# Holding back the expert layer's results until the second chunk's first tiles are gathered, and two reorderings beside it

## The chip, the cores and the metric

The kernel runs on one core of a Trainium2 chip, as one program on its five engines. The metric is device time in microseconds (us) for one launch. Two numbers stand for it: the time of unprofiled runs, given as a median of three, and the span of one profiled execution, from its first to its last instruction, from which all rows below are read. Engines go by their names in the profile: PE is TensorE, PEld its weight loads, DVE VectorE, ACT ScalarE, POOL GpSimd, SP SyncE.

## What is computed

The input `x` has 8 sequences of 256 tokens, 128 wide. It goes through attention, an expert layer, a second attention and the same expert layer again, each with a layer norm ahead and added to `x`:

```python
x = x + attn_a(layernorm(x))   # 16 heads of 64, a bias by relative position
x = x + ffn(layernorm(x))      # 8 experts, each token goes to one
x = x + attn_b(layernorm(x))   # 16 heads, causal, keys and values from a latent
x = x + ffn(layernorm(x))

def ffn(x, Wr, br, ln_g, ln_b, W1, b1, W2, b2):
    router_probs = softmax(xt @ Wr + br)
    gates, idx = max(router_probs), argmax(router_probs)
    xn = layernorm(xt) * ln_g + ln_b
    h = relu(xn @ W1[idx] + b1[idx])      # 128 -> 512
    return (h @ W2[idx] + b2[idx]) * gates  # 512 -> 128
```

## The kernel before

Each engine's program is written out by hand, step by step, and each step is a Python function `step(s)` of that engine; semaphores tie the engines together. The kernel has two halves ("st" is 0 and 1), each an attention and an expert layer. There are `NU` = 64 attention units in a half, one for each pair of heads of each sequence. In step `s` PE makes queries and keys of unit `s` (`QK`), and later the scores (`S`), the transposes of the weights (`TR`, two banks of PSUM) and the product with the values (`PV`). DVE adds the bias and finds the maximum (`S`), takes the reciprocal of the sums (`weigh`), copies the second transposed bank out of PSUM (`TR`, the tile `pt`) and splits the output into a high and a low part (`keep`, the tile `ol`). ACT takes the exponentials and copies the first bank; POOL multiplies by the reciprocals (`weigh`, the tile `ring`).

The expert layer is laid over the end of the attention: its step `n` is step `s` minus `F0` = 65, so that `n` = 0 falls on `s` = 65, while the last units of the attention are still in work. Tokens are sorted by expert through memory. DVE works out the row of each token (`choose`, `place`, within `routes`), POOL scatters the tokens' rows to `xs_scratch` (`send`, 128 rows a transfer), and SP reads them back sorted, one tile of 128 rows a transfer (`gather`, line 1504), into the slot `n % NX` of `f_xs`, with `NX` = 12 slots. There are `NF` = 25 tiles. Tiles 0 to 11 hold tokens of the first chunk (12 of 16 blocks of tokens) alone; tiles 12 to 24 may also hold tokens of the second chunk, and are gathered after the last scatter. Tiles come in groups, for which PE transposes once: group 3 is tile 12, group 4 tiles 13 to 15, group 5 tiles 16 to 19, group 6 tiles 20 to 23, group 7 tile 24.

For each tile PE makes the transposes of its group (`XT(g)`, line 459 with `f_xs`), the first layer (`H(n)`, line 708) and the second layer (`Y(n)`, line 722); ACT copies the transposed rows (`f_xt`) and applies bias and relu (`f_ht`); DVE adds the second bias, multiplies by the gate and adds the tokens themselves (`Y`, lines 1364 and 1365, the tile `f_ys`). Then POOL scatters the tile's 128 result rows to their places (`back(n)`, line 352: to `ys_scratch` in the first half, to `out` in the second); the row numbers that it scatters by are read from the tile's slot of `f_xs`. Each finished scatter raises `d_ys[n % 8]`.

The slot of a tile is used again twelve tiles later, so SP waits for the scatter of tile `n - 12` before it gathers tile `n`:

```python
for n in range(a0, a1):
    if n >= NX:
        sp.wait_ge(d_ys[(n - NX) % NY], 16 * (st * len(range((n - NX) % NY, NF, NY)) + (n - NX) // NY + 1))
    sp.dma_start(f_xs[:, n % NX, :], xs_dram[st][bass.ds(rows[g][n - a0], 128), :]).then_inc(d_xs[g], 16)
```

SP and POOL work strictly in the order of their programs. SP gathers tiles 12 to 19 in one go, then reads the row numbers of tiles 20 to 24 and gathers those. POOL, in the step in which DVE places the last tokens (`s` = 72), first sends the last two blocks of tokens and then calls `back(5)`, the scatter of tile 5's results; from there on its program in the expert layer holds only these scatters, 5 to 24.

On PE the step `n` = 12 (`F_EACH`) starts with `XT(3)`, then `Y(10)`, then `H(12)`; the step `n` = 13 with `XT(4)`, `Y(11)`, `H(13)`; the step `n` = 14 has `H(14)`, `Y(12)` and at its end `XT(5)`.

Of the kernel before, what the change touches and what calls it, by code (L numbers as in the profile page):

```python
# [18 lines left out]
NU = 8 * NB  # L19
# [8 lines left out]
F_EACH, F_MORE = K0, K0 + NE  # L28
# [3 lines left out]
AT_ONCE = (F_EACH, F_EACH + 1)  # L32
XROWS = NE * REG + NX1 * 128
GROUPS = [(0, 4), (4, 8), (8, 12), (12, 13), (13, 16), (16, 20), (20, 24), (24, 25)]
# [34 lines left out]
F0 = NU + 1  # L69
# [4 lines left out]

LAST_POST = {"sums": 68, "a": 69, "b": 70, "c": 70, "lg": 71, "gate": 71, "d": 71, "place": 72}
N_LATE = LAST_POST["b"] - F0
POST = {"a": 14, "b": 15, "c": 16, "lg": 16, "gate": 17, "d": 18, "place": 18}
INDEX = {59: 0, 60: 1, 61: 2, 63: 3, 65: 4}
INDEX_LATE = 78

WE = 512 + 128 + 4
# [7 lines left out]
def pre_at(s, part, st):  # L89

    if s == PRE_0[part]:
        return 0 if st else None
    b = at(s, PRE[part])
    return b if b else None
# [39 lines left out]
def build(nc, t):  # L134
# [186 lines left out]
    def pool_steps(st):  # L321
        U0, B0 = NU * st, NB * st
        to_send = []

        def send():
            j, r, b = to_send.pop(0)
            c = b >= NB - 2
            if r == 0:
                pool.wait_ge(d_empty[st], FILLS)
            pool.wait_ge(p_xn, B0 + b + 1)  # L330
            if j == ROUTED[b][0]:
                pool.wait_ge(v_pos, NR * st + r + 1)
            pool.indirect_dma_start(
                xs_dram[st], bass.IndirectOffsetOnAxis(ap=posi[:, j:j + 1].bitcast(U32), axis=0), row[:, j, :], None
            ).then_inc(d_row[c], 16)

        def weigh(u):
            U = U0 + u
            ring, rs = a_ring[U % 4], a_rs[U % 4]
            pool.wait_ge(v_rs, U + 1)  # L340
            for hh in range(1 if nrm1_by_dve(u) else 2):
                for it in range(2):
                    w = 128 if st and it == 0 else 256
                    q = slice(2 * hh + it, 2 * hh + it + 1)
                    i = pool.tensor_scalar(ring[:, hh, it, 0:w], ring[:, hh, it, 0:w], rs[:, q], 1.0,  # L345
                                           ALU.mult, ALU.mult)
            i.then_inc(p_nrm, 1)

        def back(n):

            pool.wait_ge(v_fy, NF * st + n + 1)
            pool.indirect_dma_start(
                ys_dram[st], bass.IndirectOffsetOnAxis(ap=f_xs[:, n % NX, 128:129].bitcast(U32), axis=0),
                f_ys[:, n % NY, :], None, bounds_check=NT * 128 - 1, oob_is_err=False).then_inc(d_ys[n % NY], 16)

        def biases(u):

            if u in (2, 4):
                pool.wait_ge(d_T[u // 2], 16)
            v, e = biased(u)  # L360
            setup(pool.tensor_copy(e, v[:, :, 255:256].rearrange("p a b -> p (a b)")))
            pool.tensor_tensor(v, over_keys(e), v, ALU.subtract).then_inc(p_T, 1)

        def step(s):
            n = s - F0
            if 3 <= s < NU + 3:
                weigh(s - 3)
            if st == 0 and s in (1, 3, 5):
                biases(s + 1)
            if (b := pre_at(s + 1 if st and s < 0 else s - 1, "a", st)) is not None and (b or s < 0):  # L370
                pool_pow(rstd, half[:, 0:2], v_var0, p_pow0, B0 + b + 1)
            if (b := at(s, 13)) is not None and b < NB - 1:
                pool_pow(r2, half[:, 0:4], v_var1, p_pow1, B0 + b + 1)
            if s == LAST_POST["sums"]:
                pool_pow(r2, half[:, 0:4], v_var1, p_pow1, B0 + NB)
            if (b := post_at(s, "a")) is not None:
                pool.wait_ge(v_xn, B0 + b + 1)
                if B0 + b == 0:
                    pool.wait_ge(d_ln, 48)
                xx = xn[:, 2 * b:2 * b + 2, :]  # L380
                pool.tensor_tensor(xx, xx, bc2(lng), ALU.mult).then_inc(p_set, 1)
                set_n[0] += 1
                pool.wait_ge(p_set, set_n[0])
                pool.tensor_tensor(xx, xx, bc2(lnb), ALU.add).then_inc(p_xn, 1)
            for _ in range(2 if s > 56 else 1):
                if to_send and s <= NU and (s % 2 == 0 or s > 56):
                    send()
            if (b := post_at(s, "place")) is not None and b in ROUTED:
                to_send.extend((j, ROUTE_NO[b], b) for j in range(*ROUTED[b]))
                while to_send and b >= NB - 2:  # L390
                    send()
            if 0 <= n - 2 < NF:
                back(n - 2)

        return step
# [87 lines left out]
    def pe_steps(st):  # L483
# [200 lines left out]
        def XT(g):  # L684
            a0, a1 = GROUPS[g]
            bank = spare(("xt", st, g), a_fx, NG * st + g + 1, 3)
            pe.wait_ge(d_xs[g], 16 * (a1 - a0) * (st + 1))
            for n in range(a0, a1):
                i = tr(bank[:, 128 * (n - a0):128 * (n - a0) + 128], f_xs[:, n % NX, 0:128])
            i.then_inc(t_fx, 1)  # L690
# [51 lines left out]
        def step(s):  # L742
            n = s - F0
            turn[:] = (7, 3) if s < 0 or s >= NU else (3, 7, 1, 2) if s % 2 else (1, 2, 3, 7)
            if 0 <= s < NU:
                QK(s)
            if st == 0 and s == 0:
                value_weights()
            for v in VALUES[st].get(s, ()):
                values(*v)  # L750
            if (b := pre_at(s, "b", st)) is not None:
                pre_b(b)
            if st and (b := pre_at(s, "c", st)) is not None:
                pre_c(b)
                if b == 0:
                    first_queries()
            if (b := at(s, 13)) is not None and b < NB - 1:
                out_2(b)
            if s < NU:
                after(s)  # L760
            if 4 <= s < NU + 4:
                TR(s - 4)
            if post_at(s, "b") == NB - 2:
                post_b(NB - 2)
            if s == max(LAST):
                out_last(*LAST[s])
            if n in AT_ONCE:
                XT(GROUP_OF[n])
                Y(n - 2)
            if n == NF - 1:  # L770
                Y(n - 2)
            if 0 <= n < NF:
                H(n)
            if (b := at(s, 12)) is not None and b < NB - 1:
                out(b)
            if s % 2 and 1 <= s < NU:
                S(s - 1)
                S(s)
            if s % 2 and 5 <= s < NU + 4:
                PV(s - 5)  # L780
                PV(s - 4)
            if s in LAST and s < max(LAST):
                out_last(*LAST[s])
            if s == LAST_POST["b"]:
                post_b(NB - 1)
            if n == F_MORE - 1:
                Y(n - 2)
                Y(n - 1)
                Y(n)
            elif 2 <= n < NF + 2 and n not in (*AT_ONCE, F_MORE, F_MORE + 1, NF - 1):  # L790
                Y(n - 2)
            for g in range(NG):
                if n == max(GROUPS[g][0] - 2, -1) and GROUPS[g][0] not in AT_ONCE:
                    XT(g)
            if s >= NU:
                after(s)
# [345 lines left out]
    def dve_steps(st):  # L1142
# [24 lines left out]
        def keep(u):  # L1167
            c = u % 8
            low(a_ol[:, c:c + 2, :].rearrange("p c n -> p (c n)"), PO[:, :],
                a_oh[:, c:c + 2, :].rearrange("p c n -> p (c n)"), a_o, (U0 + u + 2) // 2, v_o)  # L1170
# [221 lines left out]
        def step(s):  # L1392
# [7 lines left out]
                products(3)  # L1400
            if s == NU + 2:
                weigh(s - 3)
            if s % 2 == 0 and 6 <= s < LAST_KEEP:
                keep(s - 6)
            if (b := pre_at(s, "b", st)) is not None:
                pre_b(b)
            if st and (b := pre_at(s, "c", st)) is not None:
# [4 lines left out]
                extra(s)  # L1412
            if s < NU and (b := post_at(s, "a")) is not None:
                post_a(b)
            if 4 <= s < NU + 4:
                TR(s - 4)
            if s == NU + 1:
                weigh(s - 3)
                routes(s - 1)
# [9 lines left out]
            if s % 2 and 1 <= s < NU:  # L1429
                S(s - 1)  # L1430
                if (b := pre_at(s, "a2", st)) == 1:
                    pre_a2(b)
                if (b := pre_at(s, "a", st)) == 1:
                    pre_a(b)
                S(s)
            if s % 2 and 3 <= s < NU:
                weigh(s - 2)
            if (b := pre_at(s, "a", st)) is not None and b != 1:
                pre_a(b)
# [3 lines left out]
                keep(NU - 2)  # L1443
            if s == LAST_POST["sums"]:
                out_last()
            if s > NU:
                routes(s)
            if s == LAST_POST["a"]:
                post_a(NB - 1)
# [148 lines left out]
```

## Time and profile before

| what | value |
|---|---|
| unprofiled runs, median of 3 | 674.98 us (674.98 to 675.81) |
| the profiled execution, own time | 673.81 us |
| its span, first to last instruction | 672.4 us |
| PE busy | 648.0 us (96%) |
| ACT, DVE, POOL busy | 533.5, 475.9, 363.8 us |
| mean granted clock of PE | 0.999 of full speed |
| first expert layer, from its first transposes | 291 us to 357 us of the span |
| second expert layer | 604 us to the end |

A row of the timeline reads: start in us from the span's start, duration, engine, line of the kernel, operation, tiles written and read, shapes, how many instructions were merged (x8), and in brackets how long the engine sat idle ahead of it and what released it. A first layer of one tile shows as 4 matmuls in 8 records, and so does a second layer. Where a line is a helper's, as 459 and 1504, the tiles tell which step it is.

### The profile page before, as it was taken

What the parts mean: (1) busy time and instruction counts of PE and PEld (TensorE: products, weight loads), DVE (VectorE), ACT (ScalarE), POOL (GpSimd) and SP (SyncE); (2) the same over time, 40 slices, a digit from 0 to 9 for tenths busy, and PEclk for the clock granted to TensorE, in tenths of its full rate; (3) what the DMA queues carried; (4) which work ended last, traced back from release to release, by engine and by line L of the source; (5) the groups of instructions that cost most, each with busy time, mean ns of one, the idle gap of its engine ahead of it and who ended that gap; (6) DMA issues with size and microseconds to landing.
All of it is one profiled execution on the core that took longest, in us unless ns stands there. A gap on an engine that the chain in (4) does not pass through costs nothing.

```text
span 672.4 us, 17746 instructions
## 1 busy us (share of the span) xinstructions
PE 648.0 (96%) x5406; PEld 546.5 (81%) x5406; DVE 475.9 (71%) x2139; ACT 533.5 (79%) x1776; POOL 363.8 (54%) x678
## 2 busy tenths in 40 slices
PE   6999999999999999999998999999999999999997
PEld 5778887888888888779996788888888888777996
DVE  4866767776786767887755767687768776887743
ACT  3987888788897878675765989898989898976664
POOL 4654545475546654635653545465755575562655
PEclk9999999999999999999999999999999999999999
DMA  9999899994000000034321000000000000021140
GB/s 271 286 332 332 215 290 331 331 329 147 1 1 18 17 1 1 33 97 155 113 72 53 2 2 1 2 2 9 17 11 1 10 25 3 9 85 52 39 134 11
DMA packets 67468, 64.65 MB, mean 96 GB/s; under 512 B 7793, under 2 KB 63998, under 8 KB 67120
## 3 DMA queue, kind: packets, MB, share of 16 engines
q1 hardware_dynamic: 62624, 56.41, 28.4%
q0 software_dynamic: 3136, 6.34, 2.8%
q10 hardware_dynamic: 1616, 0.79, 0.5%
q8 instruction: 45, 0.74, 0.5%
q14 instruction: 47, 0.39, 0.2%
HBM read 19.93 MB, written 44.75 MB: 96 GB/s over the span
## 4 chain that ended last, share of the span: by engine, by line
PE 80%; DVE 9%; issue 4%; ACT 3%; DMA 2%; POOL 1%; SPq 0%; DVEq 0%; POOLq 0%; ACTq 0%
PE ps L459 15%; PE ps L568 14%; PE ps L605 14%; PE ps L454 10%; PE ps L456 8%; PE ps L455 8%; PE ps L722 5%; PE ps L708 4%; DVE ring L1197 2%; ACT ring L900 2%; PE ps L642 1%; DMA wkn<-in_w_qkv 1%; DMA xs_scratch<-row,posi 1%; PE ps L660 1%; DMA f_xs<-xs_scratch 1%
## 5 line engine op out<-in xcount | busy, mean ns | idle before, releaser
L345 POOL TENSOR_SCALAR ring<-ring,rs 128x256 f32<-128x256 f32 (+1 forms) x500 | 218.4, 454 | 217.4 <-DVE rs L1208 217.0
L900 ACT ACTIVATE ring<-ring,mn 128x256 f32<-128x256 f32 (+1 forms) x512 | 243.3, 488 | 0.0
L459 PE MATMUL ps<-ident,ring 128*128 128x128 f32 x896 | 121.4, 275 | 4.2 <-POOL ring L345 2.0
L568 PE MATMUL ps<-qk 64*128 64x256 f32 (+1 forms) x1024 | 115.3, 364 | 0.8 <-DVE mn L1197 0.6
L605 PE MATMUL ps<-pt,v 128*64 128x256 f32 (+1 forms) x1024 | 111.9, 359 | 1.4 <-DVE pt L1224 0.6
L459 PEld LDWEIGHTS ps<-ident,ring 128*128 128x128 f32 x896 | 102.1, 142 | 11.2 <-POOL ring L345 3.5
L900 ACT ACTIVATION_READ_ACCUMULATOR ring<-ring,mn 128x1 f32 x512 | 104.0, 203 | 0.0
L605 PEld LDWEIGHTS ps<-pt,v 128*64 128x64 f32 x1024 | 65.6, 136 | 45.8 <-issue 14.8
L568 PEld LDWEIGHTS ps<-qk 64*128 64x128 f32 x1024 | 82.6, 187 | 18.9 <-issue 10.2
L868 ACT COPY qk<-ps 128x512 f32<-128x512 f32 x128 | 74.8, 584 | 24.9 <-PE ps L456 23.5
L1197 DVE CUSTOM_DVE_ANT_0 ring<-ps,cm 128x128 f32<-128x128 f32 (+1 forms) x256 | 73.6, 350 | 4.3 <-PE ps L568 4.3
L1226 DVE COPY pt<-ps 128x512 f32<-128x512 f32 x64 | 44.1, 689 | 35.1 <-PE ps L459 35.1
L454 PE MATMUL ps<-xth,wqkh 128*128 128x256 f32 x192 | 65.5, 341 | 0.0
L949 ACT ACTIVATE f_ht<-ps,f_w 128x128 f32<-128x128 f32 x136 | 38.6, 373 | 23.6 <-PE ps L708 23.6
L1197 DVE CUSTOM_DVE_ANT_0 ring<-ps,T 128x256 f32<-128x256 f32 x136 | 55.5, 417 | 0.0
L456 PE MATMUL ps<-xtl,wqkh 128*128 128x256 f32 x192 | 54.4, 283 | 0.0
L455 PE MATMUL ps<-xth,wqkl 128*128 128x256 f32 x192 | 54.1, 282 | 0.0
L722 PE MATMUL ps<-w,f_ht 128*128 (+1 forms) x400 | 52.9, 277 | 0.9 <-ACT f_ht L949 0.9
L822 ACT ACTIVATE oh<-ps 128x512 fp32r<-128x512 f32 x64 | 38.3, 599 | 18.9 <-PE ps L605 18.8
L454 PEld LDWEIGHTS ps<-xth,wqkh 128*128 128x128 f32 x192 | 36.4, 190 | 19.0 <-issue 17.5
L722 PEld LDWEIGHTS ps<-w,f_ht 128*128 128x128 f32 x400 | 48.3, 192 | 2.4 <-issue 2.0
L1197 DVE CUSTOM_DVE_ANT_1 ring<-ps,T 128x256 f32<-128x256 f32 x120 | 50.0, 417 | 0.2 <-PE ps L568 0.2
(211 smaller groups left out, 1341.5 us busy)
## 6 DMA issues: line engine op xcount, KB each, us to landing
xs_scratch<-padt SPq DMA_DIRECT2D x16, 2064.0 KB, 19.6
f_xs<-xs_scratch SPq DMA_DIRECT2D x50, 129.0 KB, 2.4
w<-in_W SPq DMA_DIRECT2D x16, 256.0 KB, 6.0
xs_scratch<-padt SPq DMA_DIRECT2D x2, 1677.0 KB, 19.7
T<-in_bias SPq DMA_DIRECT2D x2, 512.0 KB, 7.7
T<-in_bias SPq DMA_DIRECT2D x1, 1024.0 KB, 10.6
bu<-in_w_kv_up SPq DMA_DIRECT2D x1, 1024.0 KB, 7.6
row<-in_x SPq DMA_DIRECT2D x1, 768.0 KB, 12.5
```

The source lines that it names most:

```text
L345: i = pool.tensor_scalar(ring[:, hh, it, 0:w], ring[:, hh, it, 0:w], rs[:, q], 1.0, ALU.mult, ALU.mult)
L454: pe.matmul(out, ah, bh, start=first, stop=False)
L455: pe.matmul(out, al, bh, start=False, stop=False)
L456: return pe.matmul(out, ah, bl, start=False, stop=last)
L459: return pe.transpose(out, src, ident[:, :])
L568: i = pe.matmul(PS[u % 2][hh][:, 256 * it:256 * it + w], qk[rows, 128 * it:128 * it + 128], qk[rows, 256:256 + w], start=True, stop=True)
L605: i = pe.matmul(PO[64 * hh:64 * hh + 64, col + lo:col + 256], a_v[b % 2][:, jt, 128 * c + 64 * hh:128 * c + 64 * hh + 64], a_pt[(U0 + u) % ...
L722: i = pe.matmul(y_bank(n)[:, 0:128], f_ht[n % 3][:, 128 * f:128 * f + 128], w2[:, bass.ds(e * 4 + f, 1), :].rearrange("p a n -> p (a n)"), ...
L868: act.copy(a_qk[(U0 + u) % 2][:, :], PT_[:, :]).then_inc(a_t, 1)
L900: i = act.activation(ring[:, hh, it, 0:w], ring[:, hh, it, 0:w], ACT.Exp, bias=mn[:, q], scale=-1.0, accum_out=sm[:, q])
L1197: i = dve.tensor_tensor_reduce(ring[:, hh, it, 0:w], bank[:, 256 * it:256 * it + w], table(st, 2 * c + hh, it), 1.0, BIG, ALU.add, ALU.min ...
L1226: i = dve.tensor_copy(pt[:, 1, :], PP[1][:, :])
```

## The change

- POOL: ahead of `back(HOLD)`, `HOLD` being 72 - 65 - 2 = 5, it waits until groups 3 and 4 (tiles 12 to 15) have been gathered. So from tile 5 on no result is sent while these tiles are on their way. This holds in both halves.
- PE: in the step `n` = 12 the second layer `Y(10)` stands ahead of the transposes `XT(3)`.
- DVE, at the end of each attention: the copy `TR(60)` stands ahead of `keep(58)` and of part 3 of `index`; the reciprocal of unit 59 stands ahead of `S(61)`; and `place` of the block pair 12, 13 (`routes(66)`) moves from the end of step 66 into step 67, behind two copies of expert weights and the copy `TR(63)`.

```diff
+HOLD = LAST_POST["place"] - F0 - 2
-INDEX = {59: 0, 60: 1, 61: 2, 63: 3, 65: 4}
+INDEX = {59: 0, 60: 1, 61: 2, 65: 4}
...
         def back(n):
+            if n == HOLD:
+                for m in AT_ONCE:
+                    g = GROUP_OF[m]
+                    pool.wait_ge(d_xs[g], 16 * (GROUPS[g][1] - GROUPS[g][0]) * (st + 1))
             pool.wait_ge(v_fy, NF * st + n + 1)
...
             if n in AT_ONCE:
+                if n == F_EACH:
+                    Y(n - 2)
                 XT(GROUP_OF[n])
-                Y(n - 2)
+                if n > F_EACH:
+                    Y(n - 2)
...
+            if s == NU:
+                TR(s - 4)
             if s % 2 == 0 and 6 <= s < LAST_KEEP:
                 keep(s - 6)
+            if s == NU:
+                index(3)
...
-            if 4 <= s < NU + 4:
+            if 4 <= s < NU + 4 and s != NU:
                 TR(s - 4)
+            if s == NU + 3:
+                routes(s - 1)
...
+                if s == NU - 3:
+                    weigh(s - 2)
                 S(s)
-            if s % 2 and 3 <= s < NU:
+            if s % 2 and 3 <= s < NU and s != NU - 3:
                 weigh(s - 2)
...
-            if s > NU:
+            if s > NU and s != NU + 2:
                 routes(s)
```

POOL at the end of the first half's attention, before: the two scatters of the last tokens to `xs_scratch`, then the results.

```order
L381 TENSOR_TENSOR row<-row,lng 128x2x128 [waits v_xn]
L384 TENSOR_TENSOR row<-row,lnb 128x2x128 [waits p_set]
L352 DMA ys_scratch<-f_ys,f_xs 2048x128 [waits v_fy] x3
L333 DMA xs_scratch<-row,posi 18048x258 [waits v_pos,p_xn]
L333 DMA xs_scratch<-row,posi 18048x258 [waits p_xn]
L352 DMA ys_scratch<-f_ys,f_xs 2048x128 [waits v_fy] x17
```

The same stretch of POOL in the changed kernel.

```order
L387 TENSOR_TENSOR row<-row,lng 128x2x128 [waits v_xn]
L390 TENSOR_TENSOR row<-row,lnb 128x2x128 [waits p_set]
L358 DMA ys_scratch<-f_ys,f_xs 2048x128 [waits v_fy] x3
L335 DMA xs_scratch<-row,posi 18048x258 [waits v_pos,p_xn]
L335 DMA xs_scratch<-row,posi 18048x258 [waits p_xn]
L358 DMA ys_scratch<-f_ys,f_xs 2048x128 [waits v_fy,d_xs4,d_xs3]
L358 DMA ys_scratch<-f_ys,f_xs 2048x128 [waits v_fy] x16
```

No row has changed its place; the first of the 17 results, tile 5's, now also waits for the gathers of groups 3 and 4, and 16 stand behind it.

DVE in steps 66 and 67 of the first half, before: the copy `TR(62)`, `place` of blocks 12 and 13 (the rows from `bas` to `posi`), two copies of expert weights and the copy `TR(63)`.

```order
L1226 COPY pt<-ps 128x512 [waits t_pv,t_tr]
L1114 COPY bas<-run 128x8
L1118 TENSOR_REDUCE row<-f_sub 128x2 [waits a_ge,v_c]
L1119 RECIPROCAL row<-row 128x2 [waits v_c]
L1122 TENSOR_TENSOR bas<-cnt,bas 128x8 [waits a_cnt,v_c]
...
L1129 CAST posi<-posf 128x2 [waits v_used]
L1357 ISA
L1357 COPY f_w<-w 128x644
...
L1226 COPY pt<-ps 128x512 [waits t_pv,t_tr]
L1076 TENSOR_TENSOR ol<-ps,oh 128x512 [waits a_o]
```

The same stretch of DVE in the changed kernel.

```order
L1235 COPY pt<-ps 128x512 [waits t_pv,t_tr]
L1366 ISA
L1366 COPY f_w<-w 128x644
...
L1235 COPY pt<-ps 128x512 [waits t_pv,t_tr]
L1123 COPY bas<-run 128x8
L1127 TENSOR_REDUCE row<-f_sub 128x2 [waits a_ge,v_c]
L1128 RECIPROCAL row<-row 128x2 [waits v_c]
L1131 TENSOR_TENSOR bas<-cnt,bas 128x8 [waits a_cnt,v_c]
...
L1138 CAST posi<-posf 128x2 [waits v_used]
L1085 TENSOR_TENSOR ol<-ps,oh 128x512 [waits a_o]
```

The copy `TR(63)` no longer stands behind `place` and its wait for ACT's `cnt`; `place` now stands between that copy and `keep(62)`, the row that writes `ol`.

## Rows read from the trace of the kernel before

**Rows 1.** The page's fourth part: shares of the chain that ended last, by engine.

```profile
PE 80%; DVE 9%; issue 4%; ACT 3%; DMA 2%; POOL 1%; SPq 0%; DVEq 0%; POOLq 0%; ACTq 0%
```

**Rows 2.** Timeline of PE, first expert layer: Y(9), XT(3), H(12), XT(4), XT(5).

```profile
325.92 1.06 PE L722 MATMUL ps<-w,f_ht 128*128 x8
328.17 0.30 PE L459 MATMUL ps<-ident,f_xs 128*128 128x128 f32 x1 [1.20 <-DMA f_xs<-xs_scratch]
...
329.46 1.06 PE L708 MATMUL ps<-f_xt,w 128*128 128x128 f32 x8
330.36 0.49 PE L459 MATMUL ps<-ident,f_xs 128*128 128x128 f32 x3
...
334.35 0.60 PE L459 MATMUL ps<-ident,f_xs 128*128 128x128 f32 x4
```

**Rows 3.** Waits of SP's queue, 328 to 334 us: total us, times, longest.

```profile
SPq L1504 <- DMA ys_scratch<-f_ys,f_xs: 1.5, 1, 1.5
```

**Rows 4.** Line 1504, 331 to 331.3 us (tile 19): duration in ns, start in us.

```profile
L1504 SPq DMA_DIRECT2D f_xs<-xs_scratch x1: 333/333/333, 331.1 to 331.1; - x1
```

**Rows 5.** Timeline of POOL, first expert layer: the last tokens, then results 5, 7 and 11.

```profile
323.28 0.96 POOL L333 DMA_INDIRECT xs_scratch<-row,posi  x1 [0.30 <-issue]
324.55 0.99 POOL L352 DMA_INDIRECT ys_scratch<-f_ys,f_xs  x1 [0.30 <-issue]
...
327.13 0.98 POOL L352 DMA_INDIRECT ys_scratch<-f_ys,f_xs  x1 [0.30 <-issue]
...
333.23 0.98 POOL L352 DMA_INDIRECT ys_scratch<-f_ys,f_xs  x1 [0.90 <-DVE f_ys L1365]
```

**Rows 6.** Timeline of DVE: the instruction that released the last of these results.

```profile
332.11 0.35 DVE L1365 SCALAR_TENSOR_TENSOR f_ys<-f_ys,f_xs 128x128 f32<-128x128 f32 x1
```

**Rows 7.** Line 1504, the gather of tile 15, first expert layer: issue and landing.

```profile
L1504 SPq DMA_DIRECT2D f_xs<-xs_scratch x1: 333/333/333, 327.5 to 327.5; - x1
...
DMA to landing us min/median/max: 2.4/2.4/2.4
```

**Rows 8.** The same in the second expert layer.

```profile
L1504 SPq DMA_DIRECT2D f_xs<-xs_scratch x1: 332/332/332, 639.5 to 639.5; - x1
...
DMA to landing us min/median/max: 2.8/2.8/2.8
```

**Rows 9.** Line 352, result of tile 3, issued at 318.4 us: issue to landing.

```profile
DMA to landing us min/median/max: 2.3/2.3/2.3
```

**Rows 10.** Timeline of PE, second expert layer: XT(4) and XT(5).

```profile
642.37 0.52 PE L459 MATMUL ps<-ident,f_xs 128*128 128x128 f32 x3
...
646.39 0.60 PE L459 MATMUL ps<-ident,f_xs 128*128 128x128 f32 x4
```

**Rows 11.** Timeline of PE: PV(63) in the first and in the second half.

```profile
305.60 1.08 PE L605 MATMUL ps<-pt,v 128*64 128x256 f32 x8 [0.28 <-DVE pt L1226]
617.83 0.87 PE L605 MATMUL ps<-pt,v 128*64 128x256 f32 x8 [0.64 <-DVE pt L1224]
```

**Rows 12.** Timeline of DVE: place of blocks 12 and 13, at its wait for ACT.

```profile
302.82 0.17 DVE L1122 TENSOR_TENSOR bas<-cnt,bas 128x8 f32<-128x8 f32 x1 [1.27 <-ACT cnt L923]
```

**Rows 13.** Timeline of PE: second banks of TR(59) and TR(61), first half.

```profile
285.54 0.66 PE L459 MATMUL ps<-ident,ring 128*128 128x128 f32 x4 [0.33 <-DVE pt L1226]
293.38 0.66 PE L459 MATMUL ps<-ident,ring 128*128 128x128 f32 x4 [0.56 <-DVE pt L1226]
```

**Rows 14.** Timeline of ACT: the copy that H(0) waits for.

```profile
293.31 0.57 ACT L941 COPY f_xt<-ps 128x512 f32<-128x512 f32 x1
```

**Rows 15.** Stretches at the end: us, busy time of engines, granted clock, DMA share, GB/s.

```profile
668.00:671.00 3.00, 0.76 (x7) 0.57 (x6) 0.64 (x2) 0.00 (x0) 1.97 (x3) 1.00 0.02 0
...
671.40:672.40 1.00, 0.00 (x0) 0.00 (x0) 0.00 (x0) 0.00 (x0) 0.00 (x0) 0.50 0.02 1
```

**Rows 16.** Chain that ended last: the gather of tile 12, start and length.

```profile
325.94 2.10 DMA f_xs<-xs_scratch
```

**Rows 17.** Line 1504, first gather of the second half, no result in flight.

```profile
DMA to landing us min/median/max: 2.1/2.1/2.1
```

## The prediction

> **What bounds the kernel now.** I read the chain of work that ended last first, then PE's timeline at the places that the diff touches, then the queues that feed them. PE holds four fifths of the chain [rows 1], so whatever makes PE wait at a place where it has no other work moves the end by as much. In the expert layer such a place is tile 12. PE ends `Y(9)` and sits idle 1.20 us at `XT(3)`, until tile 12 is gathered; `Y(10)`, which was ready, runs only behind it. `XT(4)` starts at 330.36 and `XT(5)` at 334.35, neither with a wait [rows 2]; in the second half these stand at 642.37 and 646.39 [rows 10].
>
> The row that decides the case is on SP. Ahead of the gather of tile 19 it waited 1.5 us for a result's scatter [rows 3] and issued it at 331.1 [rows 4]. By the code this is the result of tile 7, whose slot of `f_xs` tile 19 takes: POOL started that scatter at 327.13 [rows 5], so it was done about 3.9 us later. Tile 19 belongs to group 5, so `XT(5)` needs it. With a landing of 2.1 to 2.4 us it is in at about 333.4, some 0.9 us ahead of `XT(5)`. That is all the slack there is, and the change holds back exactly this scatter.
>
> **The hold on POOL.** Tiles 12 to 15 do not wait for any held result: by their slots they need results 0 to 3, which go out before. So the hold ends, and it ends when tile 15 has landed. Then results 5, 6 and 7 go out, 1.29 us apart (324.55 and, two later, 327.13 [rows 5]), and tiles 17, 18 and 19 each wait for one of them. Step by step for the first half, all 0.3 us earlier because of DVE's reordering (below):
> - tile 15 is issued at 327.5 - 0.3 = 327.2 and lands 2.4 us later [rows 7]: 329.6;
> - POOL starts result 5. From a release to the start of such a scatter took 0.77 us: DVE's row ends at 332.46 [rows 6], POOL's starts at 333.23 [rows 5]. With the two added waits 0.8: 330.4;
> - result 7 starts 2 x 1.29 later, at 333.0, and lands 2.3 us after that [rows 9], since no gathers crowd it as they did before: 335.3;
> - tile 19 is issued at 335.4 and lands 2.3 us later (between rows 7 and 16): 337.7; `XT(5)` follows at about 337.75.
>
> Before, it stood at 334.35: **3.4 us later**. In the second half tile 15 is issued at 639.5 - 0.65 = 638.85 and I take the same 2.4 us, as its 2.8 [rows 8] came with results beside it: landed 641.25, result 5 at 642.05, result 7 at 644.65, landed 646.95, tile 19 at 647.05 and landed 649.35, `XT(5)` at 649.4 instead of 646.39: **3.0 us later**. Behind `XT(5)` on PE stand `H(15)`, `Y(13)` and all the rest of the layer, in order; nothing overtakes. ACT and DVE have no work of their own there that could end last, so the delay goes to the end in full.
>
> Bounds: each gather lands in 2.1 to 2.8 us [rows 16, 8], twice in this sum, and the result in 2.3 (alone) to 3.9 (crowded). That gives 2.9 to 5.8 us in the first half and 2.5 to 5.4 in the second. I take the values above, since behind the hold neither kind of transfer is crowded.
>
> **What the hold buys.** With no result in flight tile 12 should land sooner. It landed 2.10 us after its issue with results in flight [rows 16], and the first gather of the second half, with none, took 2.1 us too [rows 17]. So 0 for tile 12, and up to 0.4 us for tile 15 (2.8 against 2.4), which is counted above. The Trainium skill, page "DMA: Bandwidth & Descriptors", section "Issuing engines are not separate DMA queues", says that transfers started by any engine run on the same 16 DMA engines and interleave; by that, fewer results in flight should speed the gathers, and it is the rule for this edit. Rows 16 and 17 show nothing of it for one tile.
>
> **`Y(10)` ahead of `XT(3)`.** `Y(10)` takes 0.9 us (one layer of a tile, as `H(12)` from 329.46 to 330.36 [rows 2]) and now fills most of the 1.20 us of idle time. `H(12)` then waits for ACT's copy only, and `XT(4)` for tile 15, in at 329.6: it starts at about 329.7 instead of 330.36, 0.65 us earlier, and in the second half 1.0 earlier (641.4 against 642.37). All of it ends at `XT(5)`, which waits for tile 19 whatever came before. So the gain is 0 on the path, and makes PE's idle time longer: from about 333.7 (334.35 less 0.65) to 337.75, or 4 us, and 4 us in the second half too.
>
> **DVE's reordering.** `PV(63)` waits 0.28 us in the first half and 0.64 in the second for the copy `TR(63)` [rows 11], which stood behind `place` and its wait of 1.27 us for ACT [rows 12]. Now the copy comes as soon as PE has transposed, and both waits go. `place` ends about 2 us later, so the scatters of blocks 12 and 13 go out about 2 us later; they are needed only for tile 12, some 18 us on, and POOL is idle there, so 0. The other two moves bring nothing: the second bank of `TR(59)` waits for a copy [rows 13] ahead of which DVE has as much to do as before; the second bank of `TR(61)` comes 0.56 us sooner [rows 13], but `H(0)` behind it needs ACT's copy, which ends at 293.88 [rows 14], the time at which it starts now. The waits of `PV(63)` are **0.3 and 0.65 us** earlier, and are in the sum above already, as the whole chain to tile 15 moves with them.
>
> **The clock.** PE waits 4 us at `XT(5)`, where the longest wait in the rows here is 1.20. The end of the trace shows what follows: the last matmul ends at 668.76 (0.76 us busy in the stretch from 668), the granted clock still is 1.00 up to 671, and 0.50, the lower level of 1.2 GHz, from 671.4 on [rows 15]. That is 2.6 us of idle time, and the new waits are longer. So I expect `XT(5)` and what follows to start at the lower level. How long it lasts no row shows. At half speed each us of PE's work takes one more. The shortest is the stretch that is seen, 1.06 us, which costs 0.5; one tile's two layers, 1.79 us of work, would cost 1.8; two tiles 3.6. I take 1.2 us for each half, between the first two; **2.4 us** in all, bounds 0 and 7.2. The Trainium skill, page "TensorE: Matmul & The Clock Gate", section "Part 1: The HAM clock gate", states that idling is what lowers this clock and that it comes back only after work at the lower level; row 15 agrees on the fall, and no row here shows the return.
>
> **The sum.** 673.8 (the profiled execution's own time; its span is 672.4) + 3.4 + 3.0 + 2.4 = 682.6 us. The median of the unprofiled runs is 1.2 us above that execution, which would make it 683.8; I take 683.0.
>
> **The rivals.**
> - *The clock stays up.* Then the two waits alone count: 673.8 + 6.4 = 680.2. For it: the clock fell only at the end, in one place. Against: the idle time there was shorter than here.
> - *A second wait, at `XT(6)`.* Tile 23 needs result 11, and results 8 to 11 run on behind the hold, 1.29 us apart: started at 338.2 and landed at 340.5, tile 23 in by 342.9, while `XT(6)` comes four tiles of 1.8 us behind `XT(5)`, at 345. It would decide if POOL took over 1.8 us a result, as it does only where it waits for DVE. Then about 2 us more in each half, 687.
> - *Faster: the gathers get the DMA engines to themselves.* Then they land so early that the hold ends in time. Price: `XT(4)`'s 0.65 and 1.0 us and the waits of `PV(63)`, 0.95, so 671.2. It decides at the landing of result 7: by 331.9 at the latest (334.35 less a gather). But result 7 follows tile 15's landing by 0.8 + 2.6 + 2.3 = 5.7 us, so tile 15 would have to land at 326.2, before it is even issued.
> - *No difference:* the hold costs about 1 us a half, as much as the reorderings give back, 674.5. That needs result 7 three us earlier than worked out, that is POOL sending results at once, as if it did not wait.
>
> **How the numbers follow.** The forecast, both waits and at least one fall of the clock: 0.68, 683.0. The clock stays up: 0.18, 680.2. A second wait: 0.05, 687. Faster: 0.05. No difference: 0.04. The range takes in the forecast and the case without a fall: from the lower bounds of the waits (673.8 + 2.9 + 2.5 = 679.2, rounded up towards the medians) 679.5, up to 686.5 (waits 0.6 us longer each and one more us of low clock each). A difference under 0.2%, 1.4 us, is about what can't be told from no change. Slower by more than that: 0.91; within: 0.04; faster: 0.05.
>
> **What would show it.** In the changed kernel's trace: no idle time ahead of `XT(3)` above 0.5 us; result 5 started only at about 330, straight after tile 15; SP waiting over 1 us each for results 5 and 7; a wait of about 4 us ahead of `XT(5)` put down to the gather, in both halves; a stretch of granted clock under 1.00 behind it; no wait ahead of `PV(63)`. If `XT(5)` starts without a wait, the sum is wrong from its first step, and if result 7's scatter is seen before tile 15's landing, the hold is not where I read it.

## The result and the profile after

The changed kernel takes 687.47 us (median of 8 executions, 685.76 to 689.06), the kernel before in the same comparison 674.98 us (median of 8): a ratio of 1.0192, 95% interval 1.0175 to 1.0209. By the medians that is 12.5 us slower. The forecast was 8 us slower, and its range ended at 686.5. The profiled execution of the changed kernel has a span of 687.0 us, 14.6 us more than that of before.

The timeline of PE after, in the first expert layer (start, duration, engine, line, operation, tiles, idle time ahead and releaser):

```profile
329.56 0.30 PE L465 MATMUL ps<-ident,f_xs 128*128 128x128 f32 x1 [0.26 <-DMA f_xs<-xs_scratch]
...
331.71 0.52 PE L465 MATMUL ps<-ident,f_xs 128*128 128x128 f32 x3 [0.34 <-DMA f_xs<-xs_scratch]
...
334.84 1.06 PE L728 MATMUL ps<-w,f_ht 128*128 128x128 f32 x8
339.57 1.09 PE L465 MATMUL ps<-ident,f_xs 128*128 128x128 f32 x4 [3.67 <-DMA f_xs<-xs_scratch]
340.45 1.91 PE L714 MATMUL ps<-f_xt,w 128*128 128x128 f32 x8
342.16 1.44 PE L728 MATMUL ps<-w,f_ht 128*128 128x128 f32 x8
343.43 1.06 PE L714 MATMUL ps<-f_xt,w 128*128 128x128 f32 x8
```

The rows are `XT(3)`, `XT(4)`, `Y(12)`, `XT(5)`, `H(15)`, `Y(13)`, `H(16)`; against them stand [rows 2]. `XT(3)` waits 0.26 us instead of 1.20. `XT(5)`, which waited for nothing, waits 3.67 us for a gather. `H(15)` behind it takes 1.91 us where `H(16)` takes 1.06: PE runs slowly there. `XT(6)` follows at 348.79 without a wait (668.55 in the second half), so the second wait that the prediction names as a rival did not come.

The same in the second half, `Y(12)` to `Y(13)`; against it stand [rows 10]:

```profile
653.15 1.06 PE L728 MATMUL ps<-w,f_ht 128*128 128x128 f32 x8
658.34 1.09 PE L465 MATMUL ps<-ident,f_xs 128*128 128x128 f32 x4 [4.13 <-DMA f_xs<-xs_scratch]
659.22 1.91 PE L714 MATMUL ps<-f_xt,w 128*128 128x128 f32 x8
660.92 1.91 PE L728 MATMUL ps<-w,f_ht 128*128 128x128 f32 x8
```

The timeline of POOL after, first half (the last scatter of tokens, then results 5, 6 and 7), against [rows 5]:

```profile
324.74 0.96 POOL L335 DMA_INDIRECT xs_scratch<-row,posi  x1 [0.30 <-issue]
332.41 0.99 POOL L358 DMA_INDIRECT ys_scratch<-f_ys,f_xs  x1 [6.71 <-issue]
333.71 1.00 POOL L358 DMA_INDIRECT ys_scratch<-f_ys,f_xs  x1 [0.30 <-issue]
335.01 0.98 POOL L358 DMA_INDIRECT ys_scratch<-f_ys,f_xs  x1 [0.30 <-issue]
```

POOL stands idle for 6.71 us ahead of result 5 and starts result 7 at 335.01 instead of 327.13. The waits of SP's queue from 328 to 340 us (in total, times, longest):

```profile
SPq L1521 <- DMA ys_scratch<-f_ys,f_xs: 7.3, 4, 4.9
```

Line 1521 for the one gather of tile 19, issue and landing:

```profile
L1521 SPq DMA_DIRECT2D f_xs<-xs_scratch x1: 333/333/333, 337.4 to 337.4; - x1
...
DMA to landing us min/median/max: 2.0/2.0/2.0
```

SP waits 7.3 us for results where it waited 1.5 [rows 3], issues tile 19 at 337.4 instead of 331.1 [rows 4], and `XT(5)` starts straight after its landing.

Stretches of the changed kernel (us from the start; length; busy time of PE, PEld, DVE, ACT, POOL with instructions; granted clock; DMA share; GB/s). The places are `H(0)` of the first half, `XT(5)`, the turn between the halves, and `XT(5)` of the second half:

```profile
292.00:295.00 3.00, 1.41 (x11) 1.12 (x11) 2.19 (x7) 3.00 (x12) 0.18 (x1) 1.00 0.37 107
295.30:298.50 3.20, 3.20 (x16) 2.10 (x16) 2.89 (x16) 2.33 (x10) 1.13 (x2) 0.50 0.02 5
...
336.20:339.40 3.20, 0.00 (x0) 0.00 (x0) 1.58 (x3) 0.98 (x4) 2.50 (x3) 1.00 0.54 163
339.70:342.80 3.10, 3.10 (x16) 3.10 (x16) 0.00 (x0) 0.98 (x3) 2.21 (x3) 0.50 0.59 152
343.20:346.20 3.00, 3.00 (x29) 3.00 (x28) 1.39 (x5) 2.43 (x7) 0.98 (x1) 1.00 0.36 94
...
367.00:370.10 3.10, 2.96 (x11) 2.68 (x12) 0.01 (x1) 1.17 (x2) 0.02 (x1) 0.50 0.21 59
...
657.10:663.70 6.60, 5.36 (x26) 5.39 (x26) 0.64 (x2) 1.73 (x5) 2.94 (x3) 0.50 0.54 154
```

The column to read is the third from the right: 1.00 is the clock of 2.4 GHz, 0.50 that of 1.2 GHz. PE does 16 instructions in 3.10 us at 0.50 and 29 in 3.00 us at 1.00. The profiled execution of before had 0.50 only after its last matmul [rows 15]; after, there are four such places, and only two of them lie behind the new waits.

From the starts of the same instructions in both traces the 14.6 us are made up like this (how much later each stretch ends, less how much later it began):

| stretch | forecast, us | traces, us |
|---|---|---|
| wait at `XT(5)`, first half, from `Y(0)` on | +3.7 | +3.8 |
| wait at `XT(5)`, second half, from `Y(0)` on | +3.65 | +3.6 |
| low clock behind `XT(5)`, both halves (to `XT(6)`) | +2.4 | +1.6, +2.6 |
| low clock behind `H(0)` and at the turn | 0 | +1.1, +1.2 |
| `H(0)` starts late, both halves | 0 | +0.8, +0.5 |
| from there to `Y(0)`: the waits of `PV(63)` and beside them | -0.95 | -0.5, -1.2 |
| behind the first layer's last results; `TR(59)` of the second attention | 0 | +0.5, +0.5 |
| sum | +8.8 | +14.5 |

At the last `S` of the first half, where this count starts, the changed kernel stands 0.06 us later, which makes 14.6. That hides a loss at `TR(59)` there too: the changed kernel is 0.39 us ahead of before at the last `QK`, and 0.06 behind it at the last `S`.

### The profile page after: what moved, and what is told of

The parts are those of the page before. It is cut to its first block and busy times, and to the rows that moved or that the text cites. A ratio compares the mean times of both kernels' runs of the same rounds, so it can differ in the third digit from the quotient of the medians.

```text
span 687.0 us, 17748 instructions
## 1 busy us (share of the span) xinstructions
PE 654.0 (95%) x5406; PEld 552.8 (80%) x5406; DVE 476.9 (69%) x2139; ACT 534.5 (78%) x1776; POOL 364.6 (53%) x678
```

## The experiments

The theory: the hold delays result 7, with it tile 19 and `XT(5)`; PE's idle time costs a second time through its clock. Rivals: the reorderings cost time themselves, late results do, or any hold does.

**The reorderings without the hold.**

```diff
 def back(n):
-    if n == HOLD:
-        for m in AT_ONCE: ... pool.wait_ge(d_xs[g], ...)
```

> The changed kernel without the hold on POOL; both reorderings stay. Theory (the hold costs through the slots of tiles 17 to 19, and then through the clock): the waits of 3.8 and 3.6 us ahead of XT(5) go, with them the stretches at half clock behind them (1.65 and 2.6 us), so 687.5 - 11.7 = 675.8 us, and up to 1.4 less since Y(10) ahead of XT(3) then pays: 674.4 to 675.8. Rival (the reorderings cost most of the 12.5 us): 680 or more.

Measured: 675.42 us, ratio 1.0014 (0.9999 to 1.0029). `XT(5)` starts at 333.31 without a wait. So all but 0.4 us (by the medians, 675.02 for before beside it) or 0.9 (by the ratio) of the 12.5 us go with the hold, and the reorderings together bring nothing.

**The hold without the reorderings.**

```diff
+HOLD = LAST_POST["place"] - F0 - 2
 def back(n):
+    if n == HOLD:
+        for m in AT_ONCE: ... pool.wait_ge(d_xs[g], ...)
```

> The kernel before with the hold alone. Theory: XT(5) waits in both halves as in the changed kernel, since it waits for tile 19 whatever PE did before: 675.0 + 3.7 + 3.6 + clock (1.65 + 2.6) = 686.5, between 684.5 and 687.5. Rival (reorderings): within 3 us of 675.0.

Measured: 688.21 us, ratio 1.0214 (1.0195 to 1.0233). PE's timeline, `XT(5)` of both halves:

```profile
338.05 1.09 PE L464 MATMUL ps<-ident,f_xs 128*128 128x128 f32 x4 [3.92 <-DMA f_xs<-xs_scratch]
...
659.31 0.63 PE L464 MATMUL ps<-ident,f_xs 128*128 128x128 f32 x4 [4.14 <-DMA f_xs<-xs_scratch]
```

and three stretches of it:

```profile
336.22:343.05 6.83, 5.00 (x24) 5.03 (x25) 0.42 (x2) 2.67 (x6) 3.69 (x4) 0.50 0.43 120
366.94:370.35 3.41, 3.40 (x13) 3.10 (x14) 0.00 (x0) 1.17 (x2) 0.00 (x0) 0.50 0.27 77
660.48:663.89 3.41, 3.41 (x19) 3.41 (x18) 0.65 (x2) 1.22 (x5) 0.88 (x1) 0.50 0.56 167
```

The hold alone makes both waits and the low clock behind them: `XT(5)` to `XT(6)` takes 10.00 and 9.24 us (338.05 to 348.05, 659.31 to 668.55) where before takes 7.6, which is 4.1 us for the clock. The stretch from 366.94 is a third low one, at the turn, and not behind a new wait. The time is 0.7 us above the range that was expected.

**Three more slots.** The hold stays, but tile 19 finds a free slot and no longer needs result 7. The space comes from two tables that are put into other tiles (those lines of the edit are left out here).

```diff
-NX = 12
+NX = 15
```

> The changed kernel with 15 slots of f_xs instead of 12 (room made by keeping the causal table in the padding tile and one index table in another's place): the hold stays, but tiles 16 to 19 take the slots of tiles 1 to 4, which are sent before it. Theory (the price is the reuse of slots): result 5 still starts only at about 332, XT(5) starts without a wait, 675 to 676.5 us. Rival (late results cost in themselves, on POOL, by crowding, or at the layer's end): 680 or more.

Measured: 676.30 us, ratio 1.0022 (1.0004 to 1.004). POOL holds as before, `XT(5)` does not wait:

```profile
330.16 0.99 POOL L359 DMA_INDIRECT ys_scratch<-f_ys,f_xs  x1 [6.73 <-issue]
```

```profile
648.29 0.60 PE L468 MATMUL ps<-ident,f_xs 128*128 128x128 f32 x4
```

The first row is POOL's timeline of this kernel (result 5, held 6.73 us), the second PE's (`XT(5)` of the second half; the first half's starts at 333.49, without a wait too). Late results cost nothing in themselves; the path is the slot. 0.2% are left.

**The hold at a later tile.**

```diff
-HOLD = LAST_POST["place"] - F0 - 2
+HOLD = 8
```

> The changed kernel with the hold three results later, at tile 8: results 5 to 7, which free the slots of tiles 17 to 19, go out at once, results from 8 on wait for tile 15. Theory (reuse of slots): XT(5) starts without a wait, and the time is that of the changed kernel without the hold, 675.4, or up to 1 more where results 8 to 11 come late for tiles 20 to 23. Rival (any hold of results costs): 680 or more.

Measured: 675.44 us, ratio 1.0011 (0.999 to 1.0032), with no wait at `XT(5)` in either half; POOL holds result 8 for 3.41 us. A hold behind result 7 costs nothing that can be measured.

**Filling the wait, in the changed kernel.** 32 transposes of the identity that nobody reads, into a bank that `XT(5)` overwrites.

```diff
 def XT(g):
     bank = spare(...)
+    for f in range(32 if g == 5 else 0):
+        tr(bank[:, 0:128], ident[:, :])
     pe.wait_ge(d_xs[g], 16 * (a1 - a0) * (st + 1))
```

> The changed kernel, with 32 transposes of the identity (about 3.5 us of PE) ahead of the wait at XT(5), into the bank that XT(5) overwrites: the wait stays, PE is busy in it. Theory (the clock is a price of its own, behind the wait): no stretch of half clock behind XT(5), 687.5 - 1.65 - 2.6 = 683.2 us. Rival (the slow stretch is not caused by the idle time, or costs nothing): 687.5 or more, with the half clock still there.

Measured: 685.68 us, ratio 1.0164 (1.0134 to 1.0194). Behind `XT(5)` the clock stays at 1.00, but the gain is 1.8 us instead of 4.3, since the low stretch behind `H(0)` is there (first row) and further ones stand at 366.5 and 615.7 us:

```profile
294.95:298.10 3.15, 3.15 (x15) 2.19 (x16) 2.88 (x15) 2.49 (x10) 1.12 (x2) 0.50 0.02 5
...
341.70:344.70 3.00, 3.00 (x30) 3.00 (x29) 0.80 (x3) 2.84 (x9) 1.45 (x2) 1.00 0.59 166
```

This left open what the clock had cost, so it was repeated without the reorderings.

**Filling the wait, with the hold alone.** The same transposes in the kernel with the hold and nothing else.

> The kernel before with the hold alone, as in the run with the hold alone (688.2), and 32 transposes of the identity ahead of PE's wait at XT(5), into a bank that XT(5) overwrites: they fill most of its 4 us of idle time and do nothing else; the attentions keep the order of before. Theory (the idle time lowers the clock, and the clock costs 2.4 us behind XT(5) in the first half and about 1.9 in the second): the two waits stay, the stretches of half clock behind XT(5) go, XT(5) to XT(6) takes 7.6 us in both halves as before, 688.2 - 4.3 = 683.9, range 683.0 to 685.2 with one stretch of half clock left at the turn between the halves. Rival (the stretches behind XT(5) come from something else than PE's idle time there, or the clock's loss only moves to another place): 686.5 to 688.5.

Measured: 681.51 us, ratio 1.0100 (1.0076 to 1.0125). PE's timeline, first half, and two stretches (first half, second half):

```profile
334.11 3.66 PE L464 MATMUL ps<-ident 128*128 128x128 f32 x32
338.61 0.66 PE L464 MATMUL ps<-ident,f_xs 128*128 128x128 f32 x4 [0.85 <-DMA f_xs<-xs_scratch]
```

```profile
338.60:342.00 3.40, 3.39 (x30) 3.39 (x31) 0.64 (x2) 2.39 (x6) 1.96 (x2) 1.00 0.57 160
...
656.60:660.00 3.40, 3.40 (x31) 3.38 (x31) 0.65 (x2) 1.73 (x6) 2.48 (x3) 1.00 0.40 119
```

`XT(5)` still waits for the same gather until 338.61, but the clock stays up: 6.7 us are won by idle work (688.21 less 681.51; before took 675.02 and 675.42 beside them), half of what the hold had cost. The gain is larger than expected (4.3). The two profiled executions differ by 4.2 us (688.38 and 684.18), as expected; both have a low stretch at the turn (366.94 to 370.35 above, and between 364 and 369 here). The rest of the 6.7 comes from four filled executions that by their mean clock have no low stretch anywhere, the one at the turn included. Whether the hold brings on that one is not shown; the kernel before has none in its trace, the one with two moves and no hold (below) has. The mean granted clock of each execution:

| kernel | executions | mean clock | us |
|---|---|---|---|
| before, beside the hold at tile 8 | 14 | 1.000 | 672.6 to 674.8, median 673.3 |
| the same | 14 | 0.997 | 674.6 to 676.7, median 675.4 |
| hold alone | 4 | 0.990 to 0.993 | 688.1 to 688.4 |
| hold alone, wait filled | 4 | 0.999 to 1.000 | 680.9 to 681.5 |
| the changed kernel | 10 | 0.985 to 0.993 | 685.8 to 689.1 |

(One execution of before, at 0.992, took 678.7; two of the filled kernel, at 0.997 and 0.999, took 684.2 and 683.8.) At full clock the two waits alone cost about 681.3 - 673.3 = 8.0 us, or 7.6 against the eight executions of before at 1.000 that ran beside the filled kernel (median 673.7).

**Part 3 of `index` back in its place**, first with the hold, then without:

```diff
-INDEX = {59: 0, 60: 1, 61: 2, 65: 4}
+INDEX = {59: 0, 60: 1, 61: 2, 63: 3, 65: 4}
-            if s == NU:
-                index(3)
```

> The changed kernel with part 3 of index where it stood before, in step 63; all else stays. Theory (the register load behind the index, 0.78 us, is laid bare ahead of the first expert weights, delays H(0) and sets off a stretch of half clock there in some executions): DVE goes from index to other work again, H(0) comes 0.8 and 0.5 us sooner in the two halves: 687.5 - 1.3 = 686.2, down to 685 where the half clock at 295 us goes too. Rival (H(0) waits for ACT's copy, as the profile names it, and the move costs nothing): 687.5.

Measured: 686.29 us, ratio 1.0155 (1.0119 to 1.019). Without the hold:

> The changed kernel without the hold and with part 3 of index where it stood before. Theory (hold and index are the only two parts that cost): the kernel without the hold (675.4) less 1.3 for the register load: 674.1, with the waits of PV(63) (0.3 and 0.65) and part of XT(3)'s idle time gained against before: 673.0 to 674.2. Rival (another move costs as well): 675 or more.

Measured: 674.53 us, ratio 1.0001 (0.9982 to 1.0021). Against their partners both are about 1 us faster (687.47 and 675.42), but the intervals overlap, so the medians only point there. The second is 0.3 us above its range, on the side of its rival; the part on what was wrong says which other move costs. The mechanism is seen in the traces: all five profiled kernels with the moved part (the changed one, without the hold, with 15 slots, with the hold at 8, with the wait filled) have a low stretch behind `H(0)` of one half or both, and none of the nine others has. DVE in the changed kernel:

```profile
293.22 0.17 DVE L1330 CAST f_ei<-f_row 128x12 int32<-128x12 f32 x1
294.17 0.90 DVE L1366 COPY f_w<-w 128x644 f32 x2 [0.78 <-DVE f_ei L1330]
```

and PE's `H(0)` behind it:

```profile
294.77 1.69 PE L714 MATMUL ps<-f_xt,f_w 128*128 128x128 f32 x8 [1.44 <-ACT f_xt L950]
```

`f_ei` holds the expert numbers, and the copy of the first expert's weights reads one through a register. Directly behind `f_ei` DVE stands 0.78 us until it can copy. The row of PE names ACT's copy, but that ended at 293.94 (293.37 + 0.57), 0.83 us earlier; `H(0)` starts inside the run of DVE's two copies of `f_w`. With `index` back in its place and no hold, `H(0)` waits 0.48 us, and the clock is 1.00 all through this place.

**`Y(10)` first, and `place` behind the copy.** The two moves that looked harmless, without hold and index:

```diff
+                if n == F_EACH:
+                    Y(n - 2)
                 XT(GROUP_OF[n])
...
+            if s == NU + 3:
+                routes(s - 1)
```

> The kernel before with two parts of the change alone: Y(10) ahead of XT(3) on PE, and place of blocks 12 and 13 behind the copy TR(63) on DVE. Theory: 0.3 + 0.65 from PV(63), about 0.6 and 0.9 from XT(3): 675.0 - 2.4 = 672.6 us. Rival (the gather sets the end of this stretch whatever PE does first, and place later makes the last scatter later): 675.

Measured: 673.41 us, ratio 0.9982 (0.9964 to 0.9999), in the median faster than both kernels, by what can just be told. It is not settled: at a mean clock of 1.000 its seven executions (median 673.4) are no faster than the fourteen of before beside it (673.3). In its trace `PV(63)` no longer waits, and a low stretch lies at the turn (359 to 363). `XT(4)` in its first half:

```profile
329.35 0.52 PE L459 MATMUL ps<-ident,f_xs 128*128 128x128 f32 x3 [0.23 <-DMA f_xs<-xs_scratch]
```

**`Y(10)` first, alone.**

> The kernel before with one move alone: in step 12 Y(10) stands ahead of XT(3). No hold, no reordering on DVE. The prediction counted 0.65 us in the first half and 1.0 us in the second for an earlier XT(4), which without the hold nothing would swallow at XT(5): 673.3 by that count. Theory now: XT(4) needs tile 15, which lands 0.48 us ahead of it in the first half and 0.13 us in the second, and no move on PE brings that landing forward; XT(4) then starts with a short wait for the gather, at most 0.48 and 0.13 us earlier, so 674.3 to 675.0, ratio 0.999 to 1.000. Rival (the prediction's step): XT(4) 0.65 and 1.0 us earlier and no wait ahead of it, 673.3.

Measured: 675.43 us, ratio 1.0002 (0.9983 to 1.0021). It brings nothing, and is 0.4 us above its range. `XT(4)` of both halves:

```profile
331.82 0.87 PE L459 MATMUL ps<-ident,f_xs 128*128 128x128 f32 x3 [0.93 <-DMA f_xs<-xs_scratch]
...
647.49 0.52 PE L459 MATMUL ps<-ident,f_xs 128*128 128x128 f32 x3 [0.63 <-DMA f_xs<-xs_scratch]
```

The idle time moves from `XT(3)` to `XT(4)`, which waits for tile 15. In the first half of this execution the clock falls behind these waits (0.53 from 331.9 to 335.3) and `XT(5)` starts 5.48 us behind `XT(4)` instead of 3.99. So if the two moves win anything, it is `place`'s, the waits of `PV(63)` [rows 11]; this last step is a difference of two runs whose intervals overlap, and not shown.

**Filling the lull at the turn.** Several traces have a low stretch at the turn between the halves, where PE waits for `xtl` and `ltl`. Eight idle transposes ahead of the first wait and five ahead of the second, in the kernel before and in the one with the two moves:

```diff
 def pre_c(b):
     PX = spare(("l", b), v_l, b + 1)
+    for f in range(8 if b == 0 else 0):
+        tr(PX[:, 0:128], ident[:, :])
 ...
 def QK(u):
+        for f in range(5 if U0 + u == NU else 0):
+            tr(PT_[:, 256:384], ident[:, :])
         key_ready(b)
```

> The kernel before, unchanged but for 13 transposes of the identity at the turn between the halves: 8 ahead of PE's wait for xtl (1.09 us) and 5 ahead of its wait for ltl (0.67 us), into banks that the next products overwrite. About half of the executions of before so far have a mean granted clock of 0.995 to 0.998 and take some 2 us longer than those at 1.000 (675.4 against 673.3). Theory: in most of these the clock falls at the turn, as it does in the traces of four of the other kernels; with the lull filled fewer executions are below 0.999 than of before in the same call, and the median comes to 673.3 to 674.3, ratio 0.998 to 0.9995. Rival: the stretch comes from lulls elsewhere, as in the attentions' last steps; then the share of executions below 0.999 stays at about a half, ratio 1.000.

> The two moves that were kept (Y(10) ahead of XT(3), place behind TR(63); 673.41 alone, 0.9982) with the same 13 transposes at the turn. No hold. Theory: the gain of PV(63)'s waits, 0.3 and 0.65 us, and fewer half-clock stretches than the two moves alone had (5 of 12 executions below 0.999): 672.3 to 673.2, ratio 0.996 to 0.998. Rival: the stretches come from elsewhere, so 673.4, 0.998.

Measured: 676.25 us, ratio 1.0019 (1.0004 to 1.0033), and 674.59 us, ratio 0.9992 (0.9974 to 1.0009): both about 1 us slower than without the transposes. The edit failed at its own aim, as the timeline of the first shows:

```profile
358.71 1.10 PE L459 MATMUL ps<-ident 128*128 128x128 f32 x8 [0.93 <-DVE xtl L1080]
359.56 0.36 PE L454 MATMUL ps<-xth,kdh 128*128 128x256 f32 x1
```

The bank itself becomes free only with `xtl`, so the eight transposes stand behind the wait, and the next product starts 0.85 us behind them (359.56 less 358.71). Executions at 0.997 or less were fewer (3 of 12 in each, against 10 of 23 of before beside them), and neither trace has a low stretch at the turn, where nine of the other twelve have one; but so few do not settle it, and where the low stretches of before come from stays open.

## Why the prediction was right and where it was wrong

**Right: the chain from the hold to `XT(5)`.** POOL's release behind tile 15 took 0.83 us (landed 331.58, result 5 at 332.41; forecast 0.8), result 7 landed in 2.26 us (2.3), tile 19 in 2.0 (2.3), and PE's idle time was 3.67 and 4.13 us (forecast 4 and 4). The table has both waits within 0.1 us, counted from `Y(0)`. In the second half there is some luck in that: tile 15 landed in 2.0 us (2.4 was counted), result 7 in 2.6 (2.3). The runs with the hold alone, with more slots and with the hold at tile 8 show that it is the reuse of these slots and nothing else. The waits of `PV(63)` are gone, and that of `XT(3)` is 0.26 us in the first half.

**Right: the hold buys nothing for the path.** Tile 15 landed 2.6 and 2.0 us after its issue, against 2.4 and 2.8 [rows 7, 8]: later in one half, sooner in the other. The Trainium skill, page "DMA: Bandwidth & Descriptors", section "Issuing engines are not separate DMA queues", lets all transfers interleave on the same engines, so results out of the way should help gathers; of these two landings one agrees.

**Wrong: the term for the clock.** "I take 1.2 us for each half, between the first two; 2.4 us in all." The mechanism was right, the size was not, in two ways. Behind the waits the traces show 1.64 and 2.62 us, 4.3 together. And the term put the fall only behind the new waits, while the changed kernel has two more: 1.1 us behind `H(0)` and 1.2 at the turn, 6.5 us in all. The 1.2 was a choice between two guessed lengths: the low stretch of [rows 15] is cut off by the end of the trace and says nothing on how long one lasts. Filling the wait gives the clock's share of the hold by itself, 4.2 us between the two profiled executions and 6.7 between the medians. The prediction gave 0 and 7.2 as bounds and then let the range take in only one more us for each half, and 0.6 of wait (from 683.0 these add up to 686.2, not 686.5); with its own upper bound for the clock, 683.0 - 2.4 + 7.2 = 687.8, the range would have reached the result. The Trainium skill, page "TensorE: Matmul & The Clock Gate", section "Part 1: The HAM clock gate", puts the ramp to the full clock at a kernel's start at under 1% of a typical span and calls it variable from run to run. Here the four low stretches cost 6.5 us, 0.9% of 687, and executions of one kernel do differ (0.997 and 1.000 for before).

**Wrong: "The other two moves bring nothing".** They cost, in two places. At `H(0)`, I asked what waits for the copy `TR(61)`, and not what stands behind the moved `index`: a copy whose address comes from `index`. The cover between the two was the step that the move took away; laid bare, it is 0.78 us on DVE, and `H(0)` is 0.8 and 0.5 us late. At `TR(59)`, DVE was to have "as much to do as before" ahead of the copy; the same rows took longer. PE in the second half, then POOL and DVE in the first:

```profile
608.52 0.55 PE L465 MATMUL ps<-ident,ring 128*128 128x128 f32 x3 [1.66 <-DVE pt L1233]
```

```profile
281.10 1.84 POOL L347 TENSOR_SCALAR ring<-ring,rs 128x256 f32<-128x256 f32 x4
281.98 0.56 DVE L1321 TENSOR_SCALAR f_e<-f_e 128x8 f32<-128x8 f32 x1
282.57 0.48 DVE L1322 TENSOR_TENSOR f_g<-iota_s,f_e 128x96 f32<-128x96 f32 x1
```

The second bank waits 1.66 us where both banks of before wait 0.51 and 0.47, and 1.49 in the first half (0.51 and 0.33). From the start of the last `QK` to that of the last `S` PE takes 3.26 and 3.65 us instead of 2.81 and 3.20, so 0.4 us is lost in each half. The same 0.4 is in all seven profiled kernels with the reciprocal of unit 59 moved ahead, and in none of the seven without. With the reciprocal, POOL's multiplication starts earlier, and part 2 of `index` now runs beside it: its first two rows take 0.56 and 0.48 us, against 0.13 and 0.26 before, where POOL started only with the second of them. That the overlap is what slows them is argued from these rows and was not tried. Behind the waits of `TR(59)` and `H(0)` (1.49 and 1.44 us) the clock falls in the first half (1.41 us busy of 3.00 from 292, then 0.50).

**Wrong, without effect here: `XT(4)` 0.65 and 1.0 us earlier.** Tile 15 was forecast at 329.6 and landed at 331.58, as the chain up to it was late. But even without the hold this gain is not to be had: the run with `Y(10)` first alone puts the wait at `XT(4)`, 0.93 and 0.63 us. In the prediction it was swallowed by `XT(5)`, so the sum did not use it.

**Not foreseen:** 0.5 us at the end of the first layer, a wait of PE behind the layer's last results. What makes them late was not followed.

## What to carry to other kernels

Where a buffer's slots are used again, a release that is held back moves every gather that takes a slot over, so find the first one whose slack is smaller than the hold; here three slots more (676.30 us), or a hold three results later (675.44), took nearly all of the price away. A wait of some us on PE is paid twice, once as idle time and once through the clock behind it, and the second price belongs into the range with its upper bound. An instruction that writes an index loses its cover when it is moved to right ahead of the one that reads it through a register.

## What was not expected of the hardware

- The clock fell inside a kernel whose PE is 95% busy, behind lulls that hold no wait over 1.7 us (at 295 in the changed kernel, at the turn in others), in some executions and not in others of the same kernel. For before this is the whole difference between 673.3 and 675.4 us.
- Idle transposes made a kernel 6.7 us faster in the median (688.21 and 681.51), where they ran inside a wait.
- A result's scatter at the end of the first layer landed in 3.6 us where others near it took 2.1 and 2.3:

```profile
DMA to landing us min/median/max: 2.1/2.3/3.6
```

This is line 358 of the changed kernel from 352 to 356.5 us, three results. Why that one is slow was not tried.
